# Key norms of local attention: from a transposed sum and a spreading transfer to full products with blocks of ones

**Trace summary.** One profiled execution on the slowest core, in us unless ns is written; L12 is line 12 of the kernel. 1 busy time (PEld: TensorE's weight loads), 2 busy tenths in 40 slices (PEclk: granted clock), 3 DMA queues, 4 the chain that ended last, 5 costly groups with the idle time before them and its releaser, 6 DMA issues. The chain is left out here.

```text
span 10140.8 us, 156224 instructions
## 1 busy us (share of the span) xinstructions
PE 6380.9 (63%) x50624; PEld 3634.1 (36%) x50624; DVE 4287.9 (42%) x9059; ACT 3885.0 (38%) x7910; POOL 2651.9 (26%) x2280
## 2 busy tenths in 40 slices
PE   7999999955555555555555555555555555555555
PEld 3444444423333333333333333333333333333333
DVE  5666666633333333333333333333333333333333
ACT  3555554533333333333333333333333333333333
POOL 2111111122222222222222222222222222322222
PEclk9999999977777777777777777777777777777777
DMA  3333333334444444444444444444444444444443
GB/s 71 64 64 64 66 63 63 64 55 39 39 39 38 45 45 38 38 38 45 43 39 38 40 46 46 39 39 39 39 48 41 38 40 39 47 40 38 38 38 42
DMA packets 175759, 465.91 MB, mean 46 GB/s; under 512 B 37356, under 2 KB 53612, under 8 KB 168732
## 3 DMA queue, kind: packets, MB, share of 16 engines
q1 hardware_dynamic: 173340, 453.94, 42.6%
q10 hardware_dynamic: 1536, 0.40, 0.0%
HBM read 122.55 MB, written 29.11 MB: 15 GB/s over the span
## 5 line engine op out<-in xcount | busy, mean ns | idle before, releaser
L1341 PE MATMUL b_pt<-ident,probs 128*128 128x128 f32 x3072 | 584.6, 320 | 2610.4 <-POOL probs L1048 2610.4
L1102 ACT ACTIVATE probsT<-b_pt 128x512 f32<-128x512 f32 x768 | 458.5, 597 | 3682.0 <-PE b_pt L1341 3680.5
L1178 DVE TENSOR_REDUCE psums<-probs 128x4 f32<-128x512 f32 (+1 forms) x768 | 469.6, 611 | 3212.9 <-ACT probs L1121 3103.4
L1121 ACT ACTIVATE probs<-b_sc,nb,rq 128x96 f32<-128x96 f32 (+1 forms) x3072 | 1110.8, 444 | 1037.5 <-DVE nb L1246 1036.8
L1341 PEld LDWEIGHTS b_pt<-ident,probs 128*128 128x128 f32 x3072 | 372.7, 157 | 2743.4 <-POOL probs L1048 2635.2
L1048 POOL TENSOR_TENSOR probs<-probs,rsums 128x512 f32<-128x512 f32 (+1 forms) x768 | 716.8, 933 | 2194.0 <-DVE rsums L1183 2192.9
L1017 POOL TENSOR_TENSOR qT<-qT,rot_p 128x1024 f32<-128x1024 f32 x192 | 450.5, 2346 | 3209.8 <-DMA rot_p<-rot_s 3209.8
L437 ACT ACTIVATE eT<-b_e 128x512 f32<-128x512 f32 (+1 forms) x1664 | 907.4, 594 | 977.1 <-PE b_e L755 971.9
L510 DVE CUSTOM_DVE_ANT_0 junk<-b_s,mq 128x1024 bf16<-128x1024 f32 (+1 forms) x1024 | 999.4, 990 | 456.9 <-PE b_s L737 413.4
L1208 DVE TENSOR_TENSOR rot_s<-b_qk,rot_tab 128x512 f32<-128x512 f32 x768 | 526.5, 686 | 763.4 <-ACT sq L1131 763.4
L1394 PE MATMUL b_qk<-xs,weights 128*128 128x256 f32 x3072 | 812.3, 402 | 44.2 <-POOL xs L1040 20.1
(11 more groups left out here) (128 smaller groups left out, 9157.9 us busy)
## 6 DMA issues: line engine op xcount, KB each, us to landing
rot_p<-rot_s SPq DMA_DIRECT2D x768, 256.0 KB, 2.4
rkb<-rn_k SPq DMA_DIRECT2D x768, 128.0 KB, 17.0
k_op<-k_scr SPq DMA_DIRECT2D x576, 100.1 KB
k_scr<-kp SPq DMA_DIRECT2D x48, 400.2 KB, 3.6
ctxT<-in_ctx SPq DMA_DIRECT2D x17, 800.5 KB, 18.6
weights<-in_ffn_w SPq DMA_DIRECT2D x24, 512.0 KB, 4.9
q_op<-q_scr SPq DMA_DIRECT2D x144, 64.0 KB
mt<-in_mask_k SPq DMA_DIRECT2D x17, 416.0 KB, 20.0
```

Source lines behind the costliest of these rows:

```text
L1121: last = nc.scalar.activation(probs[:, t, k % 2, 2 * e + h, c0:P], b_sc[:, 512 * e + h * w:512 * e + (h + 1) * w], ACT.Exp, bias=nb[:, k % ...
L1341: last = nc.tensor.transpose(b_pt[:, i * P:(i + 1) * P], probs[:, t, u % 2, i, :], ident[:, :])
```

**Timings so far.**

- median time: 10139.23 us
- profiled execution: time, span: 10142.71 us, 10140.8 us
- TensorE (PE) busy: 6380.9 us (63%)
- VectorE (DVE) busy: 4287.9 us (42%)
- ScalarE (ACT) busy: 3885.0 us (38%)
- GpSimd (POOL) busy: 2651.9 us (26%)
- mean granted TensorE clock: 0.811
- first and last issue of the key norms' transfers: 2132.9 and 10011.3 us
- transfers rkb<-rn_k: 768 issues, 128.0 KB each, median 17.0 us to landing
- transfers rot_p<-rot_s: 768 issues, 256.0 KB each, median 2.4 us to landing

**Task.**

```python
def attn_layer(x, Wqkv, qs, ksc, Wo):          # 16 heads of 64
    q, k, v = jnp.split(x @ Wqkv, 3, -1)
    ...
    q = l2norm(q) * qs                          # t / max(norm(t), 1e-12)
    k = l2norm(k) * ksc
    ...
    q = q * cos * scale + rotate_half(q) * sin * scale
    k = k * cos * inv + rotate_half(k) * sin * inv
    out = local_attention(q, k, v)              # window of 32 and the one before it
    ...
for i in range(6):
    x = attn_layer(shift_tokens(x), ...) + x
    x = ffn_layer(shift_tokens(x), ...) + x
```

**Modification.** The key norms are formed with a 128 x 128 matrix of two 64 x 64 blocks of ones, one product of 512 columns for each pair of key tiles, so that each norm stands on all 64 partitions of its head. ScalarE takes the inverse root by a logarithm and an exponential for each of the four products in turn (one bank holds them). VectorE applies the limit and the multiplication in one instruction for each, in steps 4 and 5. The transfers rkb, the tile rn_k and GpSimd's limit and scaling of the keys are gone. The query norms stay as they were.

```diff
-        rn_k = sb("rn_k", [P, 512])
+        pair_full = sb("pair_full", [P, P])
...
                     swap(2)
-                    wait_apart(sp, sp_passed, s["rnk_ready"], count("rnk_ready", n, 1))
-
-                    wait_apart(sp, sp_passed, s["kn_ready"], count("kn_ready", n, 0))
-                    for c in range(4):
-                        for e in range(2):
-                            src = rn_k[32 * c + e:32 * c + e + 1, :]
-                            sp.dma_start(rkb[e * DH:(e + 1) * DH, c, :],
-                                         src.unsqueeze(1).to_broadcast([1, DH, 512])
-                                         ).then_inc(s["rkb_in"], 16)
                     swap(3)
...
 GpSimd:
-                    if A and k == 2:
-                        nc.gpsimd.tensor_scalar(rn_k[:, :], rn_k[:, :], 1e12, 0.0, ALU.min, ALU.max
-                                                ).then_inc(s["rnk_ready"], 1)
-                    if A and 4 <= k <= 5:
-                        scale_keys(k - 4)
...
 ScalarE:
-                    if A and k == 2:
-                        inverse_norms(0, rn_k)
+                    if A and 1 <= k <= 2:
+                        for i in (2 * k - 2, 2 * k - 1):
+                            inverse_norms(i, rkb[:, i, :])
                     if A and k == 4:
-                        inverse_norms(1, rn_q)
+                        inverse_norms(4, rn_q[:, :])
...
 VectorE:
+                def scale_keys(i):
+                    n, p = A[0], A[2]
+                    dve.wait_ge(s["rn_ready"], count("rn_ready", n, i + 1))
+                    dve.wait_ge(s["sum_ready"], count("sum_ready", n, i // 2 + 1))
+                    dst = kT[:, p, 2 * i:2 * i + 2, :].rearrange("p j t -> p (j t)")
+                    nc.vector.scalar_tensor_tensor(out=dst, in0=rkb[:, i, :], scalar=1e12, in1=dst,
+                                                   op0=ALU.min, op1=ALU.mult).then_inc(s["kn_ready"], 1)
...
+                    if A and 4 <= k <= 5:
+                        scale_keys(2 * k - 8)
+                        scale_keys(2 * k - 7)
...
 TensorE:
+                def key_norms(i):
+                    n = A[0]
+                    pe.wait_ge(s["sq_ready"], count("sq_ready", n, i + 1))
+                    if i == 0:
+                        pe.wait_ge(s["rq_ready"], count("rq_ready", n, 0))
+                    else:
+                        pe.wait_ge(s["ln_ready"], count("ln_ready", n, i))
+                    nc.tensor.matmul(b_nv[:, :], pair_full[:, :], sq[:, i, :], start=True, stop=True
+                                     ).then_inc(s["norm_done"], 1)
...
                     if B:
                         scores(k)
+                    if A and 1 <= k <= 2:
+                        key_norms(2 * k - 2)
...
-                    if A and k == 2:
-                        norms(0)
+                    if A and 1 <= k <= 2:
+                        key_norms(2 * k - 1)
                     if A and k == 4:
-                        norms(1)
+                        query_norms()
...
+    full = np.kron(np.eye(2), np.ones((DH, DH))).astype(np.float32)
```

More of the change, by code:

```diff
@@ L826, in ffn_phase @@
         per = dict(xs_ready=2, qk_done=8, sq_ready=8, rots_ready=8, rotc_ready=8, swap0_in=64, swap1_in=64,
-                   norm_done=2, ln_ready=2, rn_ready=2, rnk_ready=1, rkb_in=128, rqt_done=1, rq_ready=2,
-                   sum_ready=4, kn_ready=2, v_done=6, v_kept=6,
+                   norm_done=5, ln_ready=5, rn_ready=5, rqt_done=1, rq_ready=2,
+                   sum_ready=4, kn_ready=4, v_done=6, v_kept=6,
                    scores_done=8, max_ready=8, nb_ready=8, exp_ready=8, psum_ready=8, rsum_ready=8, pn_ready=8,
@@ L833, in ffn_phase @@
         owner = dict(xs_ready="pool", qk_done="pe", sq_ready="act", rots_ready="dve", rotc_ready="dve",
-                     swap0_in="sp", swap1_in="sp", norm_done="pe", ln_ready="act", rn_ready="act", rnk_ready="pool",
-                     rkb_in="sp", rqt_done="pe", rq_ready="dve", sum_ready="pool", kn_ready="pool",
+                     swap0_in="sp", swap1_in="sp", norm_done="pe", ln_ready="act", rn_ready="act", rqt_done="pe", rq_ready="dve", sum_ready="pool", kn_ready="dve",
                      v_done="pe", v_kept="act", scores_done="pe", max_ready="dve", nb_ready="dve", exp_ready="act",
@@ L856, in ffn_phase @@
         out_sent = ctx.enter_context(nc.semaphore("out_sent"))
-        N_CONSTS = 6
+        N_CONSTS = 7
         N_SETUP = 6
@@ L911, in _ @@
                              (lmask_f[:, :, :], lm[:, 0:2 * P]), (pair_ones[:, :], lm[:, 2 * P:2 * P + 32]),
-                             (mean_mat[:, :], lm[:, 2 * P + 32:]), (gate[:, :], ins["gate_f"])):
+                             (mean_mat[:, :], lm[:, 2 * P + 32:3 * P + 32]), (pair_full[:, :], lm[:, 3 * P + 32:]), (gate[:, :], ins["gate_f"])):
                 sp.dma_start(dst, src).then_inc(consts_in, 16)
@@ L955, in iteration @@
                 if A:
-                    n = A[0]
                     swap(0)
@@ L1018, in add_swapped @@
                                             ).then_inc(s["sum_ready"], 1)
[L1020 to L1026, removed]
                 for k in range(STEPS):
@@ L1051, in iteration @@
                         add_swapped(k - 1)
-                    if A and k == 2:
-                        n = A[0]
-                        wait_apart(pool, pool_passed, s["rn_ready"], count("rn_ready", n, 1))
-                        nc.gpsimd.tensor_scalar(rn_k[:, :], rn_k[:, :], 1e12, 0.0, ALU.min, ALU.max
-                                                ).then_inc(s["rnk_ready"], 1)
                     if C and k == 3:
@@ L1087, in inverse_norms @@
                     act.wait_ge(s["ln_ready"], count("ln_ready", n, i + 1))
-                    if i == 0:
-                        act.wait_ge(s["rkb_in"], count("rkb_in", n, 0))
+                    if i < 4:
+                        act.wait_ge(s["kn_ready"], count("kn_ready", n, i, back=1))
                     else:
                         act.wait_ge(s["rqt_done"], count("rqt_done", n, 0))
-                    nc.scalar.activation(dst[:, :], ln_n2[:, :], ACT.Exp, bias=eps_c[:, 2:3],
+                    nc.scalar.activation(dst, ln_n2[:, :], ACT.Exp, bias=eps_c[:, 2:3],
                                          scale=-0.5).then_inc(s["rn_ready"], 1)
@@ L1128, in iteration @@
                             act.wait_ge(s["qk_done"], count("qk_done", n, i + 1))
-                            act.wait_ge(s["norm_done"], count("norm_done", n, i // 4))
+                            act.wait_ge(s["norm_done"], count("norm_done", n, i - 3 if i >= 4 else 0))
                             nc.scalar.activation(sq[:, i % 4, :], b_qk[:, 512 * (i % 2):512 * (i % 2 + 1)], ACT.Square
                                                  ).then_inc(s["sq_ready"], 1)
-                    if A and k == 2:
-                        inverse_norms(0, rn_k)
+                    if A and 1 <= k <= 2:
+                        for i in (2 * k - 2, 2 * k - 1):
+                            inverse_norms(i, rkb[:, i, :])
                     if A and k == 4:
-                        inverse_norms(1, rn_q)
+                        inverse_norms(4, rn_q[:, :])
                     if A and 4 <= k < 7:
@@ L1314, in scores @@
                     c0, w = C0[t], P - C0[t]
-                    pe.wait_ge(s["kn_ready"], count("kn_ready", n, j0 // 4 + 1))
+                    pe.wait_ge(s["kn_ready"], count("kn_ready", n, j0 // 2 + 1))
                     pe.wait_ge(s["sum_ready"], count("sum_ready", n, 3 + j0 // 4))
@@ L1361, in values @@
                     last.then_inc(s["o_done"], 1)
-                def norms(i):
+                def key_norms(i):
                     n = A[0]
-                    pe.wait_ge(s["sq_ready"], count("sq_ready", n, 4 * i + 4))
+                    pe.wait_ge(s["sq_ready"], count("sq_ready", n, i + 1))
                     if i == 0:
@@ L1369, in norms, with query_norms @@
                     else:
-                        pe.wait_ge(s["ln_ready"], count("ln_ready", n, 1))
+                        pe.wait_ge(s["ln_ready"], count("ln_ready", n, i))
+                    nc.tensor.matmul(b_nv[:, :], pair_full[:, :], sq[:, i, :], start=True, stop=True
+                                     ).then_inc(s["norm_done"], 1)
+                def query_norms():
+                    n = A[0]
+                    pe.wait_ge(s["sq_ready"], count("sq_ready", n, 8))
+                    pe.wait_ge(s["ln_ready"], count("ln_ready", n, 4))
                     for c in range(4):
@@ L1407, in iteration @@
                                              start=True, stop=True).then_inc(s["v_done"], 1)
-                    if A and k == 2:
-                        norms(0)
+                    if A and 1 <= k <= 2:
+                        key_norms(2 * k - 1)
                     if A and k == 4:
-                        norms(1)
```

(6 more changed lines are left out.)

**Forecast.** The prediction took the local-attention stage's 96 passes to be bound by a late swap transfer, no engine being full. Its terms, -27.5 + 6 + 1 = -20.5 us a pass, gave 8170 us; it named 8200 us, range 7850 to 8600 us.

**After the run.** The kernel took 8109.59 us (median of 4 runs, 8106.13 to 8122.34), against 10136.31 us before (4 runs, 10130.63 to 10156.67). The ratio is 0.8, with a 95% interval of 0.7986 to 0.8014, so 2026.7 us went.

A forecast was written before the change was run, and what follows sets the result against it.

The forecast's parts named there:

- Its reading of the cause: Local-attention stage: the last rotary swap queues behind eight key-norm copies, so GpSimd waits some 33 us and TensorE 27.5 us.
- The saved stall: TensorE's wait for the probabilities GpSimd scales after the last swap should go: about -27.5 us a pass, all on the path.
- GpSimd's two key scalings: Removed from GpSimd by the change; said to have run inside the stall and to bring nothing more by themselves.
- The new chain of norms: Steps 1 and 2: TensorE's second norm product waits for ScalarE's logarithm ahead of the value products; estimated +6 us for both.
- at most 4.8 us for one such step: Steps 1 and 2: upper bound on the delay to the next scores, less where later scores find VectorE idle.
- Four full products: Added on TensorE: four norm products of 512 columns, about 0.82 us each, 3.3 us in all, against one short narrow set.
- VectorE's scaling: VectorE's four key scalings in steps 4 and 5, said to be mostly covered: +1 us a pass.
- The sum put down: Stall, norm chain and VectorE scaling together: -27.5 + 6 + 1 = -20.5 us a pass, times 96 = -1970 us.

**Why the prediction was right, and which terms were off.**

The forecast was 8200 us, within 7850 to 8600 us; measured were 8109.59 us, 2026.7 us less than before. Its reading of the cause holds.

**The main cause.** A pass is one sequence in one layer, and has 8 steps; a step's length here is the distance from one start of TensorE's scores to the next, averaged over many passes of a trace. In the kernel before, eight transfers spread the key norms from single partitions. In its trace SyncE took some 26.6 us to issue them in a pass (the forecast read this as the time of the transfers themselves), and the last rotary swap stood behind them. GpSimd stood some 33 us for that swap with the normalisation of probabilities behind it in its order, and TensorE stood 27.5 us for those. The change removes the transfers, and the step in which TensorE stalled fell from 34.79 to 6.23 us, -28.56 us in each of 96 passes. With the eight transfers put back ahead of the swap, unread and all else as changed, the kernel took 10378.65 us and that step was 29.46 us long. With the same transfers behind the swap it took 8491.38 us. So most of the loss was the place in the queue, not the bytes. With the old kernel's swap alone moved ahead of the copies, the time was 10348.06 us: GpSimd then stood 34.1 us in a pass for the copies at the scaling of the keys.

The Trainium skill (DMA: Bandwidth & Descriptors, section Queues, rings and completion order) says that SyncE's transfers share one row of rings, whose descriptors each DMA engine consumes in order. The traces agree: behind the copies the last swap was added 13 us after its issue, and without them no query swap held GpSimd for over 2.8 us in 3000 us of the trace.

**The saved stall, put at -27.5 us a pass, was 28.56.** The 27.5 us were TensorE's own wait; where the other 1.06 us came from was not traced. The forecast that GpSimd's two key scalings ran inside the stall and bring nothing more by themselves held. In the trace of before, one of them, 2.3 us, lies between the late swap and the probabilities that TensorE waited for, so it is part of the wait already counted; the other comes behind them. With the scaling put back on GpSimd in the changed kernel, the time was 8163.9 us, only 54 us more.

**The new chain of norms, put at +6 us a pass, cost 8.80.** This was the mis-sized term. The wait was foreseen: TensorE has the second product of a step ahead of its value and output products and needs ScalarE's logarithm for it, after the exponentials and squares. Steps 1 and 2 grew by 6.75 and 3.61 us, and step 3 gave back 1.56. The forecast allowed at most 4.8 us for one such step. Two things in it were too small.

The smaller one is a misreading. Four full products were put at 0.82 us each, 3.3 us in all, from the mean of a row; but the trace has two rows for each such product (768 rows for 384 norm products), and the four took 5.59 us a pass (536.3 us in 96 passes), or 4.41 (423.1 us) in the run told next, where the clock stayed higher.

The larger one, which was not foreseen, is that the clock falls in the wait. In one pass a wait of 3.92 us was followed by a granted clock of 0.50, half speed, and the norm, value and output products behind it took 2.07, 1.12 and 3.14 us. With the second product moved behind the output products and nothing else changed, the wait was 0.78 us, the clock stayed at 1.00, the same products took 1.12, 0.69 and 1.99 us, 2.53 us less together, and the kernel took 7298.09 us. The three steps were then only 0.87 us longer than in the old kernel. So, in that order, the four full products and the three further pairs of logarithm and exponential cost 0.87 us a pass net; the order in TensorE's queue cost 7.93. Over the whole trace the gain from that move is about half wait and half speed: TensorE stood 449.7 us less before the norm products (525.4 to 75.7), 4.68 us a pass, and was busy 382.2 us less for the same instructions (6715.6 to 6333.4), 3.98 us a pass.

The Trainium skill (TensorE: Matmul & The Clock Gate, Part 1) gives TensorE two clock levels, 1.2 GHz after idleness and 2.4 GHz when busy. The rows agree: the granted clock was 1.00 before the wait of 3.92 us and 0.50 after it.

**VectorE's scaling, put at +1 us, cost nothing that shows.** The two steps in which it runs went from 6.81 and 7.63 us to 6.45 and 7.88, -0.11 together.

**Missed altogether:** the steps around a pass's end and beginning lost 1.16 us (14.38 to 13.22), told below.

The sum put down, -20.5 us a pass, met a measured -21.04. That it came so close is partly luck. The new chain cost 2.80 us a pass more than was put down; against it stand 1.06 us more from the stall, 1.11 us less for VectorE and the 1.16 us that the sum did not have. The 8200 us named was some 30 us above that sum.

**What to carry to other kernels.**

When an engine waits for a short transfer, look at what its queue sent out before: a 26.57 us run of copies made a 2.4 us swap late, and through two engines' fixed orders it became 27.5 us of idle TensorE in every pass. Moving the late thing forward helps only if nothing that the engine needs in the same place stays behind (the old kernel with the swap moved alone became 2% slower, 10348.06 us); computing the spread values where they are needed, by a full product instead of a narrow one and copies, removed the need. And a product that waits for another engine is better placed behind the work that doesn't: here the new norms cost 8.80 us a pass with the second product of two steps ahead of that work, and 0.87 with it behind.

**What the runs showed of the hardware that was not expected.**

A copy that spreads a row of one partition over 64 took long for its size: 128 KB landed in a median of 17.0 us, while 256 KB of the swap, from 64 partitions to 64, landed in a median of 2.4 us in the same kernel. The 17.0 us hold the wait for the copies issued just before; the quickest of the 768 took 6.9 us. Why they are slow was not tried.

In the old kernel the step from a pass's last step to the next pass took 5.9 us in one pass and mostly 11.4 to 12.4 us in the next, alternating in much of each layer, and TensorE's first mask product waited 174.2 us in 34 places for nothing that the profile shows ("issue"). In the changed kernel the alternation there is gone (12.7 us in 4 places); a smaller one, 6.2 and 9.4 to 9.9 us, stands in the first step of a pass. The runs that share the new program's loops have few of the issue waits, with the copies ahead too (12.7 us in 4 places), and the old kernel with the swap moved keeps them (170.8 us in 34). So it goes with the program and not with the load of the queue. The queue that carries instructions moved 530 packets before and 260 after, which would fit late instructions; no run tested that. The two steps together are worth 1.16 us a pass, some 111 us of the 2026.7.
